# Moving three projections and the loop seam in a software-pipelined attention layer

**Trace summary.** One profiled execution on the slowest core, in us unless ns is written; L12 is line 12 of the kernel. 1 busy time (PEld: TensorE's weight loads), 2 busy tenths in 40 slices (PEclk: granted clock), 3 DMA queues, 4 the chain that ended last, 5 costly groups with the idle time before them and its releaser, 6 DMA issues.

```text
span 3439.3 us, 56766 instructions
## 1 busy us (share of the span) xinstructions
PE 3237.9 (94%) x18528; PEld 1535.6 (45%) x18528; DVE 2631.8 (77%) x5099; ACT 1773.6 (52%) x3249; POOL 1686.9 (49%) x924
## 2 busy tenths in 40 slices
PE   6999999986999999999999799999999999999996
PEld 3444444433555555555555344444443444444442
DVE  4888888874667667766666388888888888888886
ACT  3445445434666666656665344454454445545542
POOL 3556556652333333333333245656555565655565
PEclk9999999998999999999999899999999999999998
DMA  2233333212000100110010323332233333223331
GB/s 106 95 117 116 116 116 116 99 61 85 32 32 33 60 31 31 40 53 31 31 49 19 102 108 117 116 115 89 97 107 134 120 117 114 89 96 109 117 105 65
DMA packets 136247, 291.31 MB, mean 85 GB/s; under 512 B 7008, under 2 KB 115936, under 8 KB 117664
## 3 DMA queue, kind: packets, MB, share of 16 engines
q1 hardware_dynamic: 130096, 280.11, 23.6%
q10 hardware_dynamic: 6000, 9.54, 0.8%
HBM read 238.11 MB, written 51.51 MB: 84 GB/s over the span
## 4 chain that ended last, share of the span: by engine, by line
PE 69%; ACT 3%; issue 2%; DVE 1%; DMA 0%; POOL 0%; POOLq 0%; DVEq 0%; SPq 0%; ACTq 0%
PE bank L472 16%; PE bank L502 10%; PE bank L505 10%; PE bank L604 7%; PE bank L637 5%; PE bank L616 5%; PE bank L625 4%; PE bank L647 4%; PE bank L597 4%; PE bank L527 2%; PE bank L466 1%; PE bank L478 1%; ACT hb L723 1%; ACT zb L727 1%; PE bank L482 1%
## 5 line engine op out<-in xcount | busy, mean ns | idle before, releaser
L1031 DVE SCALAR_TENSOR_TENSOR wts<-vb,ucol,bank 128x512 f32<-128x512 f32 x2304 | 1532.5, 738 | 107.4 <-PE bank L505 84.9
L472 PE MATMUL bank<-wcat,hnT 128*128 128x384 f32 x2304 | 820.0, 500 | 10.0 <-ACT hnT L719 1.6
L502 PE MATMUL bank<-wts,negm 128*32 128x512 f32 x4608 | 681.9, 604 | 28.5 <-DVE wts L1031 20.1
L505 PE MATMUL bank<-wts,negm 128*3 128x512 f32 x4608 | 672.8, 596 | 0.0
L472 PEld LDWEIGHTS bank<-wcat,hnT 128*128 128x128 f32 x2304 | 417.1, 191 | 418.5 <-issue 128.9
L1321 POOL TENSOR_SCALAR hn<-ex,rinv 128x512 f32<-128x512 f32 x384 | 265.3, 692 | 666.2 <-DVE rinv L1133 408.0
L1141 DVE COPY wts<-bank 128x512 f32<-128x512 f32 x384 | 260.3, 678 | 171.9 <-PE bank L625 171.5
L913 ACT ACTIVATE ex<-o,nmax 128x512 f32<-128x512 f32 x384 | 275.8, 718 | 154.0 <-DVE nmax L1125 135.1
L1239 POOL TENSOR_TENSOR gate<-zb,zbias 128x1536 f32<-128x1536 f32 x48 | 167.8, 3496 | 353.3 <-ACT zb L727 353.3
L1125 DVE CUSTOM_DVE_ANT_0 o<-bank,negm 128x512 f32<-128x512 f32 x384 | 263.5, 686 | 62.1 <-PE bank L616 43.0
L505 PEld LDWEIGHTS bank<-wts,negm 128*3 128x3 f32 x4608 | 132.5, 86 | 364.5 <-issue 364.5
(11 more groups left out here) (97 smaller groups left out, 4411.9 us busy)
## 6 DMA issues: line engine op xcount, KB each, us to landing
vb<-vd SPq DMA_DIRECT2D x144, 1024.0 KB, 8.2
out<-res SPq DMA_DIRECT2D x64, 768.0 KB, 9.6
xin<-out SPq DMA_DIRECT2D x44, 768.0 KB, 7.9
maskb<-adj_t SPq DMA_DIRECT2D x48, 256.0 KB, 6.0
res<-out SPq DMA_DIRECT2D x16, 768.0 KB, 4.7
xin<-x SPq DMA_DIRECT2D x14, 768.0 KB, 7.9
maskb<-adj SPq DMA_DIRECT2D x16, 256.0 KB, 6.4
xin<-out ACTq DMA_DIRECT2D x4, 768.0 KB, 6.3
```

What stands on the lines that cost most here:

```text
L472: last = nc.tensor.matmul(bank[:, 0:D], hnT[:, c, n * P:(n + 1) * P], wcat[:, c, cols], start=c == 0, stop=c == KC - 1)
L502: nc.tensor.matmul(acc[32 * q:32 * q + 32, :], vals[:, s, t, Q * g + q, :], wts[:, v % 2, tt, q, :], start=t == 0, stop=t == NT - 1, tile_ ...
L505: last = nc.tensor.matmul(den[32 * q:32 * q + GROUPS, :], dden[:, s, t, Q * g + q, 2 - g:5 - g], wts[:, v % 2, tt, q, :], start=g == 0 and ...
L1031: last = nc.vector.scalar_tensor_tensor(out=wts[:, v % 2, tt, q, :], in0=vb[:, Q * g + q, :], scalar=ucol[:, s, t, Q * g + q:Q * g + q + 1 ...
```

**Timings so far.**

| | before |
|---|---|
| time of the profiled execution | 3441.07 us |
| its span | 3439.3 us |
| TensorE matmul busy | 3237.9 us (94%) |
| VectorE busy | 2631.8 us (77%) |
| ScalarE busy | 1773.6 us (52%) |
| GpSimd busy | 1686.9 us (49%) |
| TensorE's share of the chain that ended last | 69% |

**Task.**

```python
q = _heads(seq_inputs @ Wq + bq)
k = _heads(seq_inputs @ Wk + bk)
v = _heads(seq_inputs @ Wv + bv)
scores = jnp.einsum('bhqd,bhkd->bhqk', q, k) / np.sqrt(HEAD_SIZE)
bias = jnp.where(graph_mask, 0.0, NEG)[:, None]
probs = jax.nn.softmax(scores + bias, axis=-1)
ctx = jnp.einsum('bhqk,bhkd->bhqd', probs, v)
ctx = ctx.transpose(0, 2, 1, 3).reshape(seq_inputs.shape[0], seq_inputs.shape[1], H)
return ctx @ Wf + bf
```

**Patch.** Three constants of the middle layer's schedule change. In `TASK_AT` the tasks 5, 6 and 7 (two v projections and the second q) go from units 16, 17, 18 to 17, 18, 19; task 8 (the second k) goes from unit 19 to 21. VectorE's splits and ScalarE's copies follow, since they are derived from the same table. `CUT` goes from 11 to 14. No instruction is added or removed.

```diff
-TASK_AT = {10: 0, 11: 1, 12: 2, 13: 3, 14: 4, 16: 5, 17: 6, 18: 7, 19: 8, 23: 9}
+TASK_AT = {10: 0, 11: 1, 12: 2, 13: 3, 14: 4, 17: 5, 18: 6, 19: 7, 21: 8, 23: 9}
 LATE_AT = {0: 10, 1: 11, 3: 12}
 M_FIRST = 6
 AT_STATS = 3
 TURN = 3
 AT_PV = 9 + TURN
 OUT_AT = {6: 0, 7: 1, 8: 2, 9: 3}
-CUT = 11
+CUT = 14
```

**Outcome.** Run time stayed within half a per cent, up by 0.43%.

The change made the kernel slower: 3460.14 us against 3445.66 us (medians of six runs each), a ratio of 1.0043 with a 95% interval of 1.003 to 1.0056. The profiled execution took 3461.03 us, its span 3459.2 us, 19.9 us more than the span before.

The account below looks back on a forecast made before the run. TensorE was taken to set the middle layer's pace, with at most 28 us of waits recoverable. Seam -7, first v +6 and second k +14 summed to +13 us, about 3454 us, range 3432 to 3470.

Parts of the forecast that it names:

- the gain of the seam: VectorE's and ScalarE's pauses at the graph loop's jump, moved to unit 14: 1 us credited for each of 7 seams, -7 us.
- the loss by the second k: Second k at unit 21: the fourth v waits for its split, up to 1.4 us an entry, 0.9 counted, +14 us.
- the bank that k and v share: The fourth v, at unit 0 of the next entry, shares k's bank and waits for k's split at unit 23.
- the long q and k projections beside the new place: At unit 14 VectorE's seam hole falls beside these projections and should vanish; ScalarE's hole delays the exponential of unit 14 instead.
- the wait of the first v for the split of q: First v follows one more score, which waits for masking about 1.4 us in place of 1.1: +0.4 an entry, some +6 us.

**Why the prediction was right, and which of its terms were off.**

**The outcome.** 13 us of loss were forecast and 14.5 us came (3460.14 us against 3445.66 us). The direction and the main cause were right. That the size came so close is in part luck: the gain of the seam and the loss by the second k were both forecast too small, and the two errors cancelled for the most part. In time the kernel is 6 us above the 3454 us of the forecast; 4 of them come from the time before, which was 3441.64 us over three runs and is 3445.66 us over six.

**Main cause: the second k projection at unit 21.** At that place VectorE splits k too late, and TensorE stands still for it 1.27 us in every graph. The forecast saw this as a new wait of the fourth v projection for the split, up to 1.4 us a graph, and counted 0.9 us, 14 us in all. Moving that k alone in the kernel before cost 23.7 us (3469.19 us against 3445.52 us). Moving it from 21 to 20 in the changed kernel gave back 3.08 us for every two graphs, 1.54 us each, or 23 us over 15 graphs; beside the 1.27 us, TensorE's matmuls read 0.24 us a graph longer with k at 21 (132.64 against 132.17 us for two). By the medians it gave back 17.6 us (3460.14 to 3442.59 us); in the two traces the difference lies behind the layer's last mask conversion, where the change took 1635.1 us to the end of the span and the kernel with k at 20 took 1638.8 us, almost all of it in layers that are the same. So the term was too small: 14 us for 23. The durations that it was built of (2.77 us to empty k, an exponential of 0.9, a copy of 0.7, a split of 1.5) add up to 5.9 us, and the forecast said about 6.2; the v started 6.07 us after the k projection. The discount from 1.4 to 0.9 us had no row behind it.

**Why it is a wait at all.** The forecast put it down to the bank that k and v share, and that was only half of it. With the fourth v and the third q one unit later the kernel stayed at 3459.15 us: a score waited 1.44 us instead, for a masking that VectorE does behind the same split. The chain is one of order: ScalarE empties k ahead of an exponential, VectorE waits 1.85 us for that exponential, and only then gets to the split. With the split placed ahead of that wait, and nothing else changed, the kernel took 3439.43 us, and a graph 1.50 us less. With k at unit 20 the context products, 3.65 us of TensorE work behind the k projection, cover the same chain.

**The seam** is the place where all engines jump back in the loop over the graphs. The forecast credited 1 us for each of 7 seams and feared that the rest of the pause would come out elsewhere, since ScalarE's would delay an exponential and what VectorE does behind it. The loop has 7 passes and so 6 jumps back; the trace before shows VectorE's pause at six places. The seam moved alone gained 12.6 us (3432.96 us against 3445.52 us): 2.0 us for every two graphs, about the whole pause. The term was too small, and the reason given for it, the long q and k projections beside the new place, was not the right one: in that run VectorE waits 3.26 us for the score of unit 14 in graphs without a seam, since TensorE does the context products first, and 3.59 to 4.16 us in graphs with one. ScalarE waits 3.1 us for those products either way, and its exponential behind them comes no later (2.65 us after the mask conversion with a seam, 2.67 without).

**The v projections and the second q one unit further.** The forecast saw the mechanism: the wait of the first v for the split of q (0.96 us) became a wait of the score ahead of it for the masking behind that split (1.25 us). It took 1.4 us in place of 1.1 and wrote +0.4 us a graph, 6 us in all; its own two numbers give 0.3 us, and so do the runs. With the seam at unit 14 in both, the graph grew from 67.1 to 67.4 us when these three moved and k went from 19 to 20, 0.3 us or some 4.5 us in all. The kernel with the k at 21 alone (139.20 us for two graphs) differs from the whole change (137.83 us) by these three and the seam; with 2.0 us for the seam that leaves 0.6 us, again 0.3 us a graph. No run moves the three alone.

**The sum as measured**, by the periods of two graphs: seam 6 x -2.0 = -12 us, v and q 15 x 0.3 = +4.5 us, k 15 x 1.54 = +23 us; together +15.5 us, against +14.5 us of the medians, whose interval reaches from 10 to 19 us.

**What to carry to other kernels.**

When TensorE waits for another engine in a software pipeline, moving the TensorE instruction that waits may move only the name of the wait: here the v no longer waited, and the kernel took 3459.15 us in place of 3460.14. Follow the late engine's own order back to where it stands still for a third engine, and change the order there: that gave 3439.43 us. A projection with a long way through other engines belongs ahead of a long stretch of TensorE work that needs none of them; here the place before the context products was worth 23 us by the periods, 17.6 us by the medians, against the place behind them. A loop's seam belongs where the engines that pause at it wait for something else anyway; here that was worth 12.6 us, and of the moves in the diff it is the only one for which a gain was measured. Moved alone it gave the lowest median of all kernels here, 3432.96 us.

**What the runs showed of the hardware.**

At the six jumps back of the kernel before, VectorE stood still 1.93 to 2.25 us each, 12.4 us in all, for nothing that the profile shows, while TensorE passed its own jump without a gap of that kind:

```profile
1388.91 0.60 PE L625 MATMUL bank<-ident,hn 128*128 128x128 f32 x4
...
1389.27 0.70 PE L616 MATMUL bank<-k_parts,q_parts 128*128 128x512 f32 x2
...
1391.55 0.69 DVE L1125 CUSTOM_DVE_ANT_0 o<-bank,negm 128x512 f32<-128x512 f32 x1 [1.94 <-issue]
```

TensorE's jump lies between the first two lines, VectorE's ahead of the third. The Trainium skill, in "Runtime: NRT & Kernel Launch", section "Instruction fetch mechanics", says that a taken branch to code outside the engine's small instruction buffer waits until that code is fetched. A pause of 2 us on a jump agrees with that; no run here shows that the fetch is its cause. What the runs do show is that the pause can run beside a wait: at unit 14 a pause and a wait that VectorE has anyway took 3.59 to 4.16 us together, where the wait alone takes 3.26 us.
